# Scaling the transposed x by the step sizes: eight ScalarE activations in place of one VectorE multiply

**Trace summary.** The page is one execution under the profiler, slowest core; times in us unless marked ns, Lnnn a source line. Parts: engine busy times, 40 slices in busy tenths (PEclk is TensorE's granted clock), DMA queues, the critical chain, the costliest instruction groups (busy, mean ns, idle before and its releaser), DMA issues.

```text
span 890.8 us, 15899 instructions
## 1 busy us (share of the span) xinstructions
PE 741.4 (83%) x5558; PEld 574.6 (65%) x5558; DVE 663.9 (75%) x1417; ACT 407.8 (46%) x810; POOL 444.0 (50%) x378
## 2 busy tenths in 40 slices
PE   4994736631777997999989989798989998999998
PEld 2773212201455876888868778676768886878987
DVE  5664849689878879888799889798789887344342
ACT  2662726420133653445534547353545544454533
POOL 6000000000214866898758968575768984543433
PEclk9997969655987998999989999989899999999999
DMA  5557927560811110111101111010121121000000
GB/s 188 179 177 157 273 60 202 185 193 4 262 58 27 46 36 25 60 49 36 37 25 44 42 37 37 24 36 25 37 80 67 57 84 49 1 25 1 25 24 24
DMA packets 79121, 66.76 MB, mean 75 GB/s; under 512 B 22955, under 2 KB 66502, under 8 KB 79046
## 3 DMA queue, kind: packets, MB, share of 16 engines
q1 hardware_dynamic: 59382, 50.15, 19.0%
q10 hardware_dynamic: 19664, 15.63, 5.5%
HBM read 51.42 MB, written 13.11 MB: 72 GB/s over the span
## 4 chain that ended last, share of the span: by engine, by line
PE 49%; DVE 15%; issue 5%; POOL 2%; ACT 2%; POOLq 0%; DVEq 0%; ACTq 0%
PE bank L1170 10%; PE bank L972 8%; PE bank L973 8%; PE bank L974 7%; PE bank L1155 3%; DVE d_acc L1723 3%; PE bank L1100 3%; PE bank L1112 2%; DVE X L1773 2%; PE bank L1231 1%; POOL d_steps L1575 1%; PE bank L1232 1%; PE bank L1233 1%; DVE d_xc L1740 1%; PE bank L1003 1%
## 5 line engine op out<-in xcount | busy, mean ns | idle before, releaser
L1723 DVE SCALAR_TENSOR_TENSOR d_acc<-bank,cw,d_acc 128x504 f32<-128x504 f32 (+2 forms) x192 | 140.7, 733 | 51.9 <-ACT d_acc L1380 47.1
L1534 POOL TENSOR_TENSOR d_steps<-d_da_s,tri 128x1024 fp32r<-128x1024 f32 x64 | 123.2, 1926 | 25.9 <-DVE d_da_s L1685 25.9
L1555 POOL TENSOR_TENSOR d_yg<-d_y,d_zs 128x512 f32<-128x512 f32 x64 | 83.7, 1308 | 98.1 <-DVE d_y L1760 98.1
L1170 PE MATMUL bank<-w_out,d_yg 128*128 128x256 f32 x512 | 127.5, 392 | 0.0
L1546 POOL TENSOR_TENSOR d_M<-d_decay,d_G 128x512 f32<-128x512 f32 x64 | 91.1, 1423 | 32.5 <-PE bank L1155 13.7
L1519 POOL MEMSET d_gate<- 128x4 f32 x1 | 0.1, 111 | 209.6 <-POOLq L311 209.6
L1170 PEld LDWEIGHTS bank<-w_out,d_yg 128*128 128x128 f32 x512 | 92.0, 189 | 14.2
L1380 ACT ACTIVATE d_acc<-bank,cb,cw 128x512 f32<-128x512 f32 x64 | 49.8, 778 | 94.0 <-PE bank L974 93.8
L972 PE MATMUL bank<-XA,w_in 128*128 128x512 f32 x164 | 73.4, 447 | 20.4 <-DVE d_acc L1723 20.4
L1575 POOL TENSOR_TENSOR d_steps<-d_th,d_steps 128x256 fp32r<-128x256 f32 x72 | 53.0, 758 | 72.2 <-ACT d_steps L1470 70.3
L972 PE MATMUL bank<-d_XA,w_in 128*128 128x512 f32 x164 | 74.5, 454 | 16.5 <-DVE d_acc L1723 15.4
(11 more groups left out here) (283 smaller groups left out, 1858.8 us busy)
## 6 DMA issues: line engine op xcount, KB each, us to landing
cr<-in_ctx_dram SPq DMA_DIRECT2D x32, 512.0 KB, 5.7
d_w_tile<-w_low SPq DMA_DIRECT2D x64, 256.0 KB, 2.6
cr<-in_L_attn_W_in_dram ACTq DMA_DIRECT2D x16, 256.0 KB, 4.8
w_low<-a_ct ACTq DMA_DIRECT2D x16, 256.0 KB, 5.2
w_in<-e_pair SPq DMA_DIRECT2D x16, 256.0 KB, 3.6
e_pair<-cr ACTq DMA_DIRECT2D x9, 256.0 KB, 2.5
e_pair<-a_ct ACTq DMA_DIRECT2D x9, 256.0 KB, 2.7
X<-in_x_dram SPq DMA_DIRECT2D x4, 512.0 KB, 6.3
```

The source lines that it names most:

```text
L1170: mm = pe.matmul((p_o0, p_o1)[t // 2][:, half(t)], lhsT=yg[:, i % 2, P * t:P * t + P], rhs=w_out[:, c, :], start=(c == 0 and t % 2 == 0), ...
L1534: pool.tensor_tensor(steps[:, i % 2], da_s[:, g % 2, :, 2 * c:2 * c + 2].rearrange("p q (h o) -> p q h o", o=1).broadcast_to([P, 2 * GT, 2 ...
L1555: pool.tensor_tensor(yg[:, i % 2], y1[:, i % 2], zs[:, i % RING], ALU.mult).then_inc(sm["yg_done"], 1)
L1723: ins = v.scalar_tensor_tensor(a, p_x[:, :].rearrange(AL, t=T)[:, :, 0:T - back], cw[:, i % CT, k:k + 1], a, ALU.mult, ALU.add)
```

**Timings so far.**

| what | value |
|---|---|
| median of three runs | 889.48 us (887.1 to 892.78) |
| profiled execution | 892.51 us, span 890.8 us |
| TensorE busy | 741.4 us, 83% |
| VectorE busy | 663.9 us, 75% |
| ScalarE busy | 407.8 us, 46% |
| GpSimd busy | 444.0 us, 50% |
| chain that ended last, by engine | PE 49%, DVE 15%, issue 5%, ACT 2% |
| granted TensorE clock, 430 to 550 us and 670 to 740 us | 0.94 and 0.98 of full speed |
| mixes of two successive tiles start, in the chain in order of time | 482.98 us and 489.30 us |

**Computes.**

```python
x_conv = silu(conv(x @ W_in + ...))            # (tokens, 2048), after a depthwise convolution of 4 taps
dt = softplus(dt_proj + dt_bias)               # one step size per token and head
dA = exp(A * dt)
h = dA * h + dt * x_t * B_t                    # dt * x is what the change moves
y = einsum(h, C_t) + D_param * x_t
y = rmsnorm(y * silu(z)) @ W_out
```

**Patch.** The function that multiplies the transposed x (in PSUM, 128 tokens by 4 x 2 x 64) by the step sizes is taken from VectorE and written for ScalarE. In place of one multiply of 512 columns with a broadcast operand there are eight activations (Copy) of 64 columns, each with a scale of one value per partition. ScalarE runs it after the decays of tile i and ahead of the tanh for the silu of x of tile i.

```diff
@@ ScalarE
+                def scale_x(i):
+                    g, c = divmod(i, CT)
+                    act.wait_ge(sm["x_t"], i + 1)
+                    if i >= 2:
+                        act.wait_ge(sm["y_mm"], i - 1)
+                    if c == 0:
+                        act.wait_ge(sm["dt_ready"], g + 1)
+                    for t in range(GT):
+                        for h in range(2):
+                            ins = act.activation(xd[:, i % 2, t, h, :], p_t[:, P * t + HD * h:P * t + HD * h + HD], ACT.Copy,
+                                                 scale=dt_[:, g % 2, t, 2 * c + h:2 * c + h + 1])
+                    ins.then_inc(sm["xd_done"], 1)
...
                     decays(i)
+                    if i:
+                        scale_x(i - 1)
                     tanh_x(i)
...
+                scale_x(LAST - 1)
                 square(LAST - 3)
@@ VectorE
-                def scale_x(i):
-                    g, c = divmod(i, CT)
-                    v.wait_ge(sm["x_t"], i + 1)
-                    if i >= 2:
-                        v.wait_ge(sm["y_mm"], i - 1)
-                    v.tensor_tensor(xd[:, i % 2], p_t[:, :].rearrange("p (q h d) -> p q h d", q=GT, h=2),
-                                    dt_[:, g % 2, :, 2 * c:2 * c + 2].rearrange("p q (h o) -> p q h o", o=1).broadcast_to([P, GT, 2, HD]),
-                                    ALU.mult).then_inc(sm["xd_done"], 1)
...
                         silu_z(i)
-                    if 1 <= i <= LAST:
-                        scale_x(i - 1)
                     if i < LAST:
                         silu_x(i)
```

**Estimate beforehand.** TensorE was taken to set the pace in most inner-loop iterations, VectorE only at tiles with extra work (31.5 us of projection waits). The sum was 889.5 + 8 - 5 = 892.5 us, range 879 to 908 us.

**Outcome.** The edit cost 0.79% of the run time.

| what | before | after |
|---|---|---|
| median | 889.79 us (887.1 to 892.78, 4 runs) | 897.01 us (895.6 to 897.9, 4 runs) |
| ratio to before, 95% interval | | 1.0079 [1.0044, 1.0114] |
| span of the profiled execution | 890.8 us | 893.9 us |
| inner loop, first to last mix | 477.60 us | 483.81 us |
| TensorE without work in it | 35.24 us | 38.85 us |

The change made the kernel slower by 0.8%. The kernel before has one run more here than ahead of the change. The profiled span grew by 3.1 us only, as in that execution the part ahead of the loop was 3.1 us shorter (first mix at 274.78 us instead of 277.87), which the change doesn't touch. The loop itself took 6.2 us more, and the time behind the last mix was 135 us in both.

What follows compares the result with a forecast made beforehand.

Steps and rivals of the forecast that it cites:

- TensorE sets the pace at ordinary tiles, and these absorb the delay: Inner loop: mixes start 6.32 us apart; TensorE needs the tile only in its next iteration, so a 0.7 us delay is absorbed.
- Eight activations take 1.9 us, 0.23 us each: ScalarE, ahead of the tanh of x: 0.23 us estimated per 64 columns, between 0.15 and 0.51 us; about 1.9 us per tile.
- The silu of x starts 0.7 us later: VectorE: activations run 475.8 to 477.7, the tanh to 478.3, so the silu starts some 0.7 us later despite the multiply's removal.
- About 12 tiles with extra work lose 0.7 us each, +8 us: Where VectorE's extra work follows, the convolution behind it comes up to 0.7 us later; about 12 such tiles, +8 us.
- About 8 late tiles give back the multiply's 0.68 us, -5 us: Where VectorE was already late, the activations are hidden and the multiply's 0.68 us is saved; about 8 such tiles, -5 us.
- The strongest way to slower, an activation of 0.4 us each: Eight take 3.2 us, tanh 1.3 us later than reckoned, VectorE 0.3 us behind per tile: about 912 us; slower by over 1%: 0.32.

**Why the prediction held, and where its terms were off.**

The forecast was 892.5 us, no real change with a lean to slower, in a range of 879 to 908 us. Measured were 897.0 us, 0.8% above before. The main cause of the slowdown is the length of the block of eight small activations in ScalarE's fixed order. With one activation of 512 columns in its place (0.69 us instead of 1.75 us per tile) the kernel took 883.6 us, 13.4 us less than the change and 6 us less than before. Against a single later run of the changed kernel, 892.3 us, it is 8.6 us less.

- *TensorE sets the pace at ordinary tiles, and these absorb the delay.* This held. Ordinary tiles take 6.32 us before and after, although VectorE's multiply of 0.68 us is gone and ScalarE is 1.5 us busier in each. Most of the freed 44 us turned into a wait: VectorE sits idle for 57 us ahead of the silu of x until the tanh is done, a wait that the kernel before didn't have. With one activation it is 8.7 us.
- *Eight activations take 1.9 us, 0.23 us each.* They take 1.75 us: 0.35 us for one, but they overlap, so that each adds 0.20 us ((1.75 - 0.35) / 7). The Trainium skill, "ScalarE: Activation LUTs", What ACT_TABLE_LOAD costs, gives 186 ns, 0.833 ns per column and 93 ns for each per-partition operand; an estimate by it is 332 ns for 64 columns with one such scale. The trace agrees, with a median of 346 ns.
- *The silu of x starts 0.7 us later.* It was 0.44 us at the ordinary tile that the forecast was worked out for, and there the silu ended no later than before, as it ended 0.54 us behind a GpSimd multiply in both kernels. At the step sizes of the third group, where ScalarE loads a table for 1.28 us ahead of the block, it was 1.17 us, and VectorE's work on the step sizes started 6.20 instead of 5.22 us behind the start of the convolution.
- *About 12 tiles with extra work lose 0.7 us each, +8 us.* The mechanism was right, and the term left out the clock. In one trace of each kernel, by the stretches from one mix to the next, eleven took 12.0 us longer in all after the change. Two of them, 3.1 us together, had no wait at all and only a lower granted clock. Six took 0.35 to 0.78 us longer each, 2.7 us in all, and did so in a second trace of the changed kernel too (2.6 us). The other three, 6.2 us, mix waiting and clock and came out otherwise in the second trace (0.1 us shorter, 1.4 and 1.3 us longer). The largest is the third last stretch of the loop: TensorE waited 4.55 us instead of 2.99, and the granted clock over it was 0.75 instead of 1.00. It took 13.42 us instead of 9.56, and with the one ahead of it, where the lower clock fell before the change, 22.46 us instead of 20.17. Whether the longer wait brought the lower clock is not shown: at the middle of the loop a wait of 4.27 us in the kernel before went with 0.86, and one of 4.04 us with 0.73 when 50 of the 64 tiles had eight activations.
- *About 8 late tiles give back the multiply's 0.68 us, -5 us.* The size came out, but mostly by luck. In the same traces five stretches took 5.7 us less. At two of them, 2.7 us, only the clock had moved. Two more, 2.3 us, stand right behind the two that took 3.1 us longer at a lower clock, and the trace of the change can't tell this apart from what the multiply gives back. One, 0.7 us, is left. That the mechanism exists shows where the clock didn't move: with the eight activations behind the tanh, a stretch in which TensorE had waited 1.07 us before had no wait, 6.56 us instead of 7.63. With the multiply kept and the eight activations added the kernel took 903.3 us, 6.3 us more than the change. In the loops of the traces 2.7 us of this was waiting and 4.3 us matmul time, and those activations were longer (2.01 instead of 1.75 us).
- *The strongest way to slower, an activation of 0.4 us each,* did not come about: the block is 1.75 us, not 3.2 us.

A theory made after the result fell too: that only the place ahead of the tanh was to blame. With the eight activations behind the tanh the kernel took 898.0 us, no better, since VectorE then waited, up to 1.35 us at a time at B and C, for what ScalarE does next. Where the loss arises was shown in part. Eight activations at 14 of the 64 tiles, those two ahead of most of the tiles that came late, cost as much as at all (898.2 us). But with eight at the 50 others the kernel still took 892.3 us, not 884 us, with almost no extra waiting (31.0 us against 29.5 us) and 4.8 us more of matmul time. How much of that is the place where the lower clock fell and how much the block stays open. So does the share of the gain of one activation that comes from overlap: of the 12.0 us between its loop and that after the change, 4.2 us lie in the third last stretch and the one ahead, where VectorE's routing comparison took 0.43 us instead of 2.09 beside no GpSimd multiply. A second trace of the changed kernel, at 892.3 us in its only run, had no more waiting than the kernel before and 4.3 us more of matmul time.

**What to carry to other kernels.**

Freeing a busy engine gives time only where that engine ends the wait; look at what it will wait for next. Here a freed 0.68 us ahead of a tanh that comes later was, at most tiles, a gap and no gain. Judge an operation moved to an engine with slack by how long it stands ahead of that engine's next handover, not by the share of busy time: 1.75 us in eight pieces cost here what 0.69 us in one piece did not. Where one scale per 64 columns forces many small activations, count what each adds (0.20 us here), and look for tiles at which the receiving engine's next handover is urgent, both in front of the block and behind it.

**What the runs showed of the hardware.**

- Small activations overlap more than was reckoned with. Eight of 64 columns take 1.75 us at 0.35 us each, so two in a row overlap by some 0.15 us. The Trainium skill, "ScalarE: Activation LUTs", What ACT_TABLE_LOAD costs, has an overlap of about 93 ns for activations back to back; for these small ones the measurement decides.
- Two VectorE operations with both inputs in SBUF took longer while GpSimd multiplied. The routing comparison of 256 columns took 2.09 us after the change, where GpSimd had begun just before it and ended at 736.05 us, and 0.43 us with one activation in place of eight, where GpSimd had ended at 730.48 us, just before it (in the kernel before, beside a multiply too, it took 2.08 us):

```profile
734.24 2.09 DVE L1792 TENSOR_TENSOR d_xg<-d_sc 128x256 f32<-128x256 f32 x1
...
734.12 1.93 POOL L1550 TENSOR_TENSOR d_steps<-d_da_s,tri 128x1024 fp32r<-128x1024 f32 x1
```

```profile
730.55 0.43 DVE L1790 TENSOR_TENSOR d_xg<-d_sc 128x256 f32<-128x256 f32 x1
...
728.56 1.92 POOL L1548 TENSOR_TENSOR d_steps<-d_da_s,tri 128x1024 fp32r<-128x1024 f32 x1
```

The Trainium skill, "SBUF — State Buffer", Who interferes with whom, states that a VectorE instruction with two SBUF inputs contends with a GpSimd instruction that reads SBUF. The trace agrees: 2.09 us is GpSimd's rest, 736.05 - 734.24 = 1.81 us, and then 0.28 us, where the operation alone took 0.43 us. The silu of x shows the same: at one ordinary tile it ended 0.54 us behind GpSimd's multiply before and after the change, although it started 0.44 us later after. So where VectorE's operation falls beside GpSimd's multiply cost or spared up to 1.7 us here.

- The clock moves by stretches. The same matmuls around the routing of the last group took 9.04 us at a granted 1.00 in the trace after the change, and 10.57 us at 0.84 with one activation in place of the eight. As the two levels are 2.4 and 1.2 GHz, 0.84 means, as an estimate from these two times and clocks, that TensorE ran at the lower one for about a third of the stretch. Such stretches fell on other tiles in other kernels, and two traces of the changed kernel differ in them.
